# Edge layers of a fused GNN: f32 table rows, fetched rows added by VectorE, one-operand one-hots by column block

### What is the reference?

```python
def _egnn_conv(x, src, dst, edge_attr, W_msg, W_edge, W_root, b):
    msg = x[src] @ W_msg + edge_attr @ W_edge          # 53125 edges
    agg = jax.ops.segment_max(msg, dst, num_segments=x.shape[0])
    agg = jnp.where(jnp.isneginf(agg), 0.0, agg)
    return agg + x @ W_root + b
c1 = jax.nn.leaky_relu(_egnn_conv(X, src, dst, edge_attr, W1_msg, W1_edge, W1_root, b1))
c2 = jax.nn.leaky_relu(_egnn_conv(c1, src, dst, edge_attr, W2_msg, W2_edge, W2_root, b2))
```

### What does the change do?

The table in DRAM holds one f32 row of 96 in place of two f16 halves of 96. Fetched rows land in a buffer of their own. VectorE adds the PSUM sums to the fetched rows, two or three slots in one instruction, and scans those 11 slots from SBUF; the identity products are gone. The one-hots are laid out by table block j instead of by slot: one instruction compares the source slots of all 5 picked slots (640 columns) with the constant j, so 25 instructions per chunk with a single tensor operand. They are made two chunks ahead, each as TensorE has used the block's slice of the chunk between (`s_free`). TensorE goes block by block over all 5 slots, so a chunk's sums are all complete at its end. The f16 halves of the table for TensorE are made from the f32 table, in a step of their own, after it. Attributes and source rows are loaded two chunks ahead. The lent part of SBUF, saved and restored around the layers, grows from 13125 to 14721 columns. The numbers of fetched and picked slots stay.

```diff
@@ -28,14 +28,16 @@
-FETCHES = (3, 2, 3, 3)
-ROWS = sum(FETCHES)
-PICKS = CH - ROWS
-FIRST_ROW = [sum(FETCHES[:q]) for q in range(NQ)]
-FIRST_PICK = [sum(Q - f for f in FETCHES[:q]) for q in range(NQ + 1)]
-PICKED = [q * Q + i for q, f in enumerate(FETCHES) for i in range(f, Q)]
+FETCHES = ((3, 2, 3, 3), (3, 2, 3, 3))
+ROWS = max(sum(f) for f in FETCHES)
+FIRST_ROW = [[sum(fetches[:q]) for q in range(NQ)] for fetches in FETCHES]
+PICKED = [[q * Q + i for q, f in enumerate(fetches) for i in range(f, Q)] for fetches in FETCHES]
+PICKS = max(len(p) for p in PICKED)
+PICKED_ROWS = [len(p) * P for p in PICKED]
...
-LENT = 13125
+SLICES = 20
+LENT = 14721
@@ -66,7 +68,7 @@
-        y_d = [nc.dram_tensor(f"y_d{n}", [P * J, 2 * D], F16, kind="Internal").ap() for n in range(2)]
+        y_d = [nc.dram_tensor(f"y_d{n}", [P * J, D], F32, kind="Internal").ap() for n in range(2)]
@@ -151,10 +153,9 @@
-        gathered = HL32[:, 0:2 * ROWS * D].bitcast(F16).rearrange("p (z r c) -> p z r c", z=2, r=ROWS)
...
-        parts = G32.bitcast(F16).rearrange("p (j k d) -> p j k d", k=2, d=D)
@@ -170,13 +171,12 @@
-        pick = lent_columns(PICKS * J * P // 2).bitcast(F16).rearrange("p (a j e) -> p a j e", a=PICKS, j=J)
-        slot_id = lent_columns(J * P // 2).bitcast(F16).rearrange("p (j e) -> p j e", j=J)
+        pick = lent_columns(PICKS * J * P // 2).bitcast(F16).rearrange("p (j a e) -> p j a e", a=PICKS, j=J)
...
-        src_row = lent_columns(PICKS * P).bitcast(I32)
-        attr = lent_columns(Q * P)
-        ident16 = lent_columns(P // 2).bitcast(F16)
+        src_row = lent_columns(2 * PICKS * P).bitcast(I32).rearrange("p (z e) -> p z e", z=2)
+        attr = lent_columns(2 * Q * P).rearrange("p (z e) -> p z e", z=2)
+        gathered = lent_columns(2 * ROWS * D).rearrange("p (z r d) -> p z r d", z=2, r=ROWS)
@@ -389,9 +400,9 @@
                 with sp.Fori(0, NCH // 2) as it:
                     for z in range(2):
                         sp.wait_ge(s_amul, it * 2 + (n * NCH + z + 1))
-                        load_attr(bass.ds(it * (2 * P) + (z + 1) * P, P))
-                        sp.wait_ge(s_own, it * 2 + (n * NCH + z + 2))
-                        load_src(bass.ds(it * (2 * PICKS * P) + (z + 2) * PICKS * P, PICKS * P))
+                        load_attr(z, bass.ds(it * (2 * P) + (z + 2) * P, P))
+                        sp.wait_ge(s_own, it * 2 + (n * NCH + z + 3))
+                        load_src(z, bass.ds(it * PAIR_ROWS + 2 * PAIR_ROWS + z * PICKED_ROWS[0], PICKED_ROWS[z]))
                         store(it, z, 0)
                         store(it, z, 1)
                 if n == 0:
@@ -482,9 +495,7 @@
-            pool.iota(slot_id, [[1, J], [0, P]], base=0, channel_multiplier=0, allow_small_or_imprecise_dtypes=True)
             pool.iota(first_node, [[0, 1]], base=0, channel_multiplier=-J, allow_small_or_imprecise_dtypes=True)
-            pool.tensor_copy(ident16, ident[:, :])
             pool.memset(all_ones, 1.0).then_inc(s_pickc, 1)
@@ -495,12 +506,12 @@
                         pool.wait_ge(s_idx, it * 2 + (n * NCH + z + 1))
 
                         for q in range(NQ):
-                            pool.wait_ge(s_msg, it * (2 * NQ) + (n * NCH * NQ + z * NQ + q + 1))
+                            pool.wait_ge(s_scan, it * (2 * CH) + (SCANNED + n * T + (z - 2) * CH + (q + 1) * Q))
 
                             pool.sem_inc(s_turn, 1)
-                            for i in range(FETCHES[q]):
+                            for i in range(FETCHES[z][q]):
                                 t = q * Q + i
-                                gather(gathered[:, z, FIRST_ROW[q] + i, :], y_d[n], idx_ring[:, z, t:t + 1]
+                                gather(gathered[:, z, FIRST_ROW[z][q] + i, :], y_d[n], idx_ring[:, z, t:t + 1]
                                        ).then_inc(s_gat[z][q], 16)
 
                 for h in range(2):
@@ -659,35 +670,27 @@
                     for z in range(2):
                         bank = PS[4 * z:4 * z + NQ]
 
-                        pe.wait_ge(s_attr, it * 32 + 16 * (n * NCH + z + 1))
+                        pe.wait_ge(s_attr[z], it * 16 + 16 * (n * (NCH // 2) + 1))
                         pe.wait_ge(s_scan, it * (2 * CH) + (SCANNED + n * T + (z - 1) * CH))
                         for i in range(Q):
                             for q in range(NQ):
                                 rows = slice(q * DE, (q + 1) * DE)
-                                mm = pe.matmul(bank[q][:, i * D:(i + 1) * D], attr[rows, i * P:(i + 1) * P],
+                                mm = pe.matmul(bank[q][:, i * D:(i + 1) * D], attr[rows, z, i * P:(i + 1) * P],
                                                wattr[rows, 1, :], start=(i == 0), stop=False)
                         mm.then_inc(s_amul, 1)
-                        for q in range(NQ):
-                            f = FETCHES[q]
-                            for i in range(f, Q):
-                                a = FIRST_PICK[q] + i - f
-                                pe.wait_ge(s_pick, it * (2 * PICKS) + ((n * NCH + z) * PICKS + a + 1))
-                                for j in range(J):
-                                    for k in range(2):
-                                        pe.matmul(bank[q][:, i * D:(i + 1) * D], pick[:, a, j, :], parts[:, j, k, :],
-                                                  start=False, stop=False)
-                            pe.wait_ge(s_gat[z][q], it * (16 * f) + 16 * f * (n * (NCH // 2) + 1))
-                            for k in range(2):
-                                mm = pe.matmul(bank[q][:, 0:f * D], ident16,
-                                               gathered[:, z, FIRST_ROW[q]:FIRST_ROW[q] + f, k * D:(k + 1) * D],
-                                               start=False, stop=(k == 1))
-                            mm.then_inc(s_msg, 1)
+                        for j in range(J):
+                            pe.wait_ge(s_pick, it * (2 * J) + ((n * NCH + z) * J + j + 1))
+                            for a, t in enumerate(PICKED[z]):
+                                q, i = divmod(t, Q)
+                                for k in range(2):
+                                    mm = pe.matmul(bank[q][:, i * D:(i + 1) * D], pick[:, j, a, :], parts[:, j, k, :],
+                                                   start=False, stop=(j == J - 1 and k == 1 and i == Q - 1))
+                            mm.then_inc(s_free, 1)
                 pe.wait_ge(s_scan, SCANNED + (n + 1) * T)
                 pe.transpose(PS[6][0:D, 0:P], running[:, CH - 1, :], ident[:, :]).then_inc(s_lastT, 1)
                 pe.wait_ge(s_carry, n + 1)
@@ -789,21 +790,31 @@
                 with act.Fori(0, NCH // 2) as it:
                     for z in range(2):
 
+                        act.wait_ge(s_pick, it * (2 * J) + J * (n * NCH + z + 1))
+                        own(z, it * 16 + 16 * (n * (NCH // 2) + 2))
+
                         for q in range(NQ):
-                            f = FETCHES[q]
+                            f = FETCHES[z][q]
                             act.wait_ge(s_gat[z][q], it * (16 * f) + 16 * f * (n * (NCH // 2) + 1))
                         index(z, bass.ds(it * (2 * CH) + (z + 2) * CH, CH))
 
-                        act.wait_ge(s_pick, it * (2 * PICKS) + PICKS * (n * NCH + z + 1))
-                        own(z, it * 32 + 16 * (n * NCH + z + 3))
...
+
+            def high_part(n, g):
+
+                if n == 0:
+                    act.wait_ge(s_dep, group_done(2, g))
+                else:
+                    if g >= 3:
+                        act.wait_ge(s_table_v, g - 2)
+                act.activation(group(parts, g)[:, :, 0, :], group(G, g), ACT.Copy).then_inc(s_high2, 1)
@@ -874,9 +889,12 @@
-            for g in range(NG):
-                act.activation(group(parts, g)[:, :, 0, :], PS[g][:, 0:GR * D].rearrange("p (j d) -> p j d", d=D),
-                               ACT.Copy, scale=table_scale[:, 3:4]).then_inc(s_part1, 1)
+            for g in range(3):
+                act.activation(group(G, g), PS[g][:, 0:GR * D].rearrange("p (j d) -> p j d", d=D),
+                               ACT.Copy, scale=table_scale[:, 3:4]).then_inc(s_table_a, 1)
+            act.wait_ge(s_table_a, 3)
+            for g in range(NG):
+                high_part(1, g)
             edges(1)
@@ -958,44 +976,72 @@
-            def one_hots(z, a, first, last):
-
-                return dve.tensor_tensor(
-                    pick[:, a, first:last, :],
-                    own_slot[:, z, a, :].unsqueeze(1).to_broadcast([P, last - first, P]),
-                    slot_id[:, first:last, :], ALU.is_equal)
+            def one_hots(z, j):
+
+                picks = len(PICKED[z])
+                return dve.tensor_scalar(pick[:, j, 0:picks, :].rearrange("p a e -> p (a e)"),
+                                         own_slot[:, z, 0:picks, :].rearrange("p a e -> p (a e)"), float(j), None,
```

(185 more changed lines are left out.)

12 lines of the change are left out of this document (4 added, 8 removed).

### Where does the old version spend its time?

The page is one execution under the profiler, slowest core; times in us unless marked ns, Lnnn a source line. Parts: engine busy times, 40 slices in busy tenths (PEclk is TensorE's granted clock), DMA queues, the critical chain, the costliest instruction groups (busy, mean ns, idle before and its releaser), DMA issues.

```text
span 1506.8 us, 49118 instructions
## 1 busy us (share of the span) xinstructions
PE 1217.7 (81%) x20221; PEld 1146.5 (76%) x20221; DVE 1069.6 (71%) x2491; ACT 243.9 (16%) x545; POOL 714.3 (47%) x674
## 2 busy tenths in 40 slices
PE   1089989868989888998479898999899339879898
PEld 0078889658879788888368888888788339879898
DVE  7699735559888988889328888788888684663322
ACT  0477541320000000000130000000000010000201
POOL 4400000037777777777547777777777540000000
PEclk9999989959999999999659999999999769999999
DMA  5300050014444444434223444444443440000000
GB/s 131 102 2 1 10 213 8 30 51 127 129 119 134 118 136 117 136 113 133 60 70 110 119 134 119 134 119 131 123 133 110 140 147 2 2 1 1 1 8 27
DMA packets 58800, 131.88 MB, mean 88 GB/s; under 512 B 16636, under 2 KB 19181, under 8 KB 57709
## 3 DMA queue, kind: packets, MB, share of 16 engines
q1 hardware_dynamic: 36860, 94.01, 18.3%
q0 software_dynamic: 21872, 36.91, 11.7%
HBM read 78.65 MB, written 52.21 MB: 87 GB/s over the span
## 4 chain that ended last, share of the span: by engine, by line
POOL 33%; PE 29%; issue 15%; DVE 11%; DMA 9%; ACT 1%; POOLq 1%; SPq 0%; DVEq 0%; ACTq 0%
POOL HL L442 31%; PE psall L616 17%; DMA HL<-y_d,idx_ring 7%; PE psall L652 4%; DVE X L1165 3%; DVE X L1164 3%; PE psall L683 2%; POOL A L442 2%; PE psall L633 2%; PE psall L547 1%; PE psall L687 1%; DVE G L920 1%; DMA A<-dst_rows,weights 1%; ACT XT L774 1%; PE psall L558 1%
## 5 line engine op out<-in xcount | busy, mean ns | idle before, releaser
L442 POOL DMA_INDIRECT HL<-y_d,idx_ring x572 | 622.1, 1088 | 226.3 <-issue 224.2
L683 PE MATMUL psall<-G,A 128*128 128x96 f16 x13000 | 617.9, 211 | 0.0
L683 PEld LDWEIGHTS psall<-G,A 128*128 128x128 f16 x13000 | 601.4, 101 | 10.9 <-issue 1.2
L967 DVE TENSOR_TENSOR A<-A 128x768 f16<-128x768 f16 (+3 forms) x837 | 566.9, 678 | 0.0
L986 DVE SCALAR_TENSOR_TENSOR A<-A,reset,psall 128x96 f32<-128x96 f32 x832 | 253.3, 304 | 117.8 <-PE psall L687 110.1
L616 PE MATMUL psall<-HL,A 128*128 128x192 f16 x3125 | 268.3, 250 | 56.1 <-DMA A<-lent_d 40.6
L616 PEld LDWEIGHTS psall<-HL,A 128*128 128x128 f16 x3125 | 266.7, 139 | 57.0 <-DMA A<-lent_d 40.9
L951 DVE TENSOR_REDUCE G<-psall 128x96 f32<-128x192 f32 x125 | 43.4, 356 | 163.8 <-PE psall L616 162.8
L687 PE MATMUL psall<-HL,A 128*128 128x288 f16 (+1 forms) x416 | 82.5, 280 | 85.1 <-DMA HL<-y_d,idx_ring 83.1
L801 ACT ACTIVATE idx_ring<-src_i 128x16 int32 (+1 forms) x54 | 11.5, 215 | 758.3 <-DMA HL<-y_d,idx_ring 758.3
L687 PEld LDWEIGHTS psall<-HL,A 128*128 128x128 f16 x416 | 26.3, 98 | 99.7 <-DMA HL<-y_d,idx_ring 98.0
(11 more groups left out here) (190 smaller groups left out, 695.7 us busy)
## 6 DMA issues: line engine op xcount, KB each, us to landing
run_d<-A SPq DMA_DIRECT2D x104, 384.0 KB
A<-in_src_t SPq DMA_DIRECT2D x54, 320.0 KB
A<-in_edge_attr SPq DMA_DIRECT2D x53, 256.0 KB
HL<-y_d,idx_ring POOLq DMA_INDIRECT x572
lent_d<-A SPq DMA_DIRECT2D x1, 6562.5 KB, 22.3
A<-lent_d SPq DMA_DIRECT2D x5, 1312.5 KB, 5.7
X<-in_x SPq DMA_DIRECT2D x2, 1200.0 KB, 6.1
y_d<-G SPq DMA_DIRECT2D x10, 240.0 KB, 2.0
```

Of the source, the lines that this page charges most:

```text
L442: return pool.indirect_dma_start(out=dest, out_offset=None, in_=table, in_offset=bass.IndirectOffsetOnAxis(ap=index, axis=0))
L683: pe.matmul(bank[q][:, i * D:(i + 1) * D], pick[:, a, j, :], parts[:, j, k, :], start=False, stop=False)
L967: return dve.tensor_tensor(pick[:, a, first:last, :], own_slot[:, z, a, :].unsqueeze(1).to_broadcast([P, last - first, P]), slot_id[:, fir ...
```

### What were the times without the change?

| | kernel before |
|---|---|
| device time, median of 3 | 1512.51 us |
| the profiled execution: its time / its span | 1508.66 / 1506.8 us |
| TensorE (PE) busy | 1217.7 us (81%) |
| VectorE (DVE) busy | 1069.6 us (71%) |
| GpSimd (POOL) busy | 714.3 us (47%) |
| ScalarE (ACT) busy | 243.9 us (16%) |
| granted TensorE clock, mean share of full | 0.918 |
| chain that ended last: POOL / PE / issue / DVE / DMA | 33 / 29 / 15 / 11 / 9% |

### Faster or slower?

The kernel now needs 4.9% less time.

The change took the kernel from 1512.11 us (median of 4 runs, 1510.73 to 1516.15) to 1438.3 us (median of 4, 1434.8 to 1442.46): a ratio of 0.951, 95% interval 0.948 to 0.954. The gain of 73.8 us is twice the forecast 35, and more than the 54 us (50 + 5 - 1) that the terms of the prediction add up to at most.

A forecast was written before the change was run, and what follows sets the result against it. GpSimd's fetches bound the edge loops; 34 to 50 us from shorter fetches plus 0 to 5 at layer starts and ends, less about 1 for the restore, made 35 us less likeliest: 1477 us, or 1535 if VectorE became the bound.

The forecast's parts named there:

- the 54 us (50 + 5 - 1): Whole kernel: at most 50 us from shorter fetches, 5 from layer starts and ends, less about 1 for the larger restore.
- GpSimd is the bound, TensorE and VectorE have slack: Edge loops: GpSimd starts a fetch every 1.37 us, 15.07 us per chunk; TensorE needs 13.6 and VectorE 12.9.
- The excess of a fetch over 0.945 us comes from the compares: Edge loops: fetches average 1.088 us; the excess of 0.14 us was put down to VectorE's two-operand f16 compares.
- 0.06 to 0.09 us less on each fetch, 34 to 50 us in all: Edge loops: fetches wait behind shorter, rarer VectorE instructions, saving 0.7 to 1.0 us per chunk.
- Starts and ends of the layers give 0 to 5 us: Starts and ends of the layers: a further gain of 0 to 5 us.
- VectorE as the new bound, if the compares run at 0.4 us: Edge loops: VectorE's 45 instructions per chunk with semaphore waits need 15.5 us or more, making 1535 us; no chance given.

### Why the prediction had the mechanism right and the size wrong

**The main cause.** GpSimd's indirect fetches of table rows set the pace of the edge loops, and a fetch that begins inside one of VectorE's f16 compares waits for it to end. Compares with one operand in place of two are short enough that the fetches run at nearly their shortest time: 0.978 us on average against 1.088, with 0.94 the shortest, 62.5 us in all. With one-operand compares alone put into the kernel before (its one-hots then hold wrong values) it took 1442.6 us, and the full change 1438.3, against 1512 to 1513 before: 70 of the 74 us.

**GpSimd is the bound, TensorE and VectorE have slack: right.** In both kernels fetches follow each other with 0.3 us between. The rest of the change, with the 82.5 us of identity products that TensorE lost and the rearrangement of rows, slices and buffers, is left with about 4 us, and not in the loops: from the first to the last fetch of the two layers it is 728.6 us with the compares alone and 731.4 with the full change. With the rearrangement but two-operand compares the kernel took 1566.1 us, 53 more than before: up to 7 compares then follow each other with no scan between, and 46 fetches that began there took 2.7 to 3.4 us. The rearrangement is what makes compares with one constant give the right one-hots; by itself, in this one run, it costs.

**The excess of a fetch over 0.945 us comes from the compares: right.** In the kernel before, 332 fetches began more than 0.03 us into a compare with over 0.10 us of it left. All but one ended 0.80 to 0.85 us behind that compare's end, and they hold 81.7 of the 84.4 us by which all fetches exceed 0.94 us. I had laid it on compares with two operands. The runs say time in flight: two-operand compares of one block (0.23 us) left the mean fetch at 0.948 us and the kernel at 1424.4; one-operand compares made as long as the old ones (0.56 and 0.98 us) held fetches up even more, 1.202 us and 1582.7.

**"0.06 to 0.09 us less on each fetch, 34 to 50 us in all": the step that failed.** It was 0.110 us less, 62.5 us in all. I had made the wait smaller in proportion to the compares' share of the time. Two things shrank at once. The fetches that were caught in a compare fell from 332 to 114, and the wait of a caught one from 0.246 to 0.164 us (0.129 without one fetch of 5.1 us ahead of the first loop). That a shorter compare leaves less to wait for could be foreseen. That so few are caught could not be read from the durations: had fetches begun at random, I estimate from the two traces 330 caught before and 190 after (572 times the share of the loops' 793 and 731 us in which a compare is over 0.03 us in and has over 0.10 us left). Before it fits. After, 206 fetches began in the first 0.03 us of a compare and slipped in, so the moments at which they begin are not random, and what sets them no run shows.

A rule that I fitted afterwards is not shown either: that the wait grows with the square of a compare's length. Half the sum of the squares of the times from start to start, over the length of a chunk, is (12 x 0.47² + 4 x 0.9²) / 2 / 15.3 = 0.19 us per fetch before, and 0.05 for 25 compares of 0.24 us in 14.1 us; the ratio is 3.8, and the excess over 0.94 us fell from 0.148 to 0.038 us, a ratio of 3.9. But the sizes are about 30% too large, and the other runs miss it: the same sum gives 0.08 us for one-operand compares alone (measured 0.034), 0.19 for those with twice the columns (0.262), and 0.12 for the changed kernel with two-operand compares (0.257).

**"Starts and ends of the layers give 0 to 5 us": too low, and partly not the change's.** The first fetch of layer 1 began 8.1 us earlier in the profiled run, the one of layer 2 gained 2.6 us more, the tail 1.3. Of the 8.1, 3.6 us were there before the table rows were made, behind adjacency products that the change hardly touches; TensorE's granted clock from 200 to 250 us was 0.94 before and 1.00 after. Kernels with the first part of before began to fetch at 319.8, 323.2 and 325.2 us, the changed one with two-operand compares at 319.8. So a few us of this move from run to run.

**VectorE as the new bound, if the compares run at 0.4 us: it did not come.** The compares took 0.34 us each, VectorE was busy 84 of 100 us, and the fetches still followed each other with 0.3 us between. The price set on this was off by a little: 52 chunks times 0.5 us added to 1512 make 1538 us, not 1535.

The Trainium skill, SBUF — State Buffer, section "SBUF: two separate sides", says that VectorE and GpSimd share a pair of ports, locked by whichever instruction comes first, and that descriptors of transfers issued by GpSimd can't be written while VectorE runs a 2-port mode. The traces agree in kind: a fetch caught in a compare ended 0.82 us behind its end, one that began with the compare wasn't held up and the compare took longer (0.37 us against 0.315), and of the 135 fetches of the changed kernel that began in an operation with an operand in PSUM none took over 1.00 us. It also says that an instruction with two SBUF inputs blocks only a GpSimd instruction that reads SBUF. Here the two-operand f16 compares held up 97% of the fetches that met them, and the f32 scans with both inputs in SBUF hold a fetch too: of the 31 that began more than 0.03 us into one with over 0.10 us left, six took 1.00 to 1.04 us and ended 0.82 us behind the scan. That costs little, 1 us in all, since a scan lasts 0.31 us. A fetch takes its indices from SBUF, so this does not contradict the page, but no run here tells which access waits.

### What carries over to other kernels?

Where GpSimd's indirect transfers set the pace, read their duration against the shortest in the same trace, and see what VectorE does at the moment when the long ones begin: a busy engine off the bound can be what stretches it. To price such a wait, count in the trace how many transfers begin well inside such an instruction and what is then left of it. The share of busy time alone made the gain too small here (34 to 50 us against 62.5), because shorter instructions are both met less often and leave less to wait for. Allow a wide range: when in the instruction a transfer begins decides whether it waits, and that moved with every change (332 caught, then 114, 106, 378 and 54). Change the one property in the old kernel, even if its output is then useless, before crediting a rearrangement: here one instruction form brought 70 of 74 us. And look at the instructions that follow each other with nothing between: seven two-operand compares in a row held a fetch for 2.7 to 3.4 us, start to end.

### What did the runs show of the hardware?

- An indirect fetch of 128 rows of 384 bytes takes 0.94 us on GpSimd and 0.30 us to the next, wherever nothing holds it up.
- A fetch that begins more than 0.03 us into an f16 compare, with over 0.10 us of it left, ends 0.80 to 0.85 us behind that compare's end: 331 of 332 with two operands in the kernel before, 113 of 114 with one operand in the changed one. One that begins with the compare (up to 0.05 us ahead of it before, in its first 0.03 us after) isn't held up: 64 of 66, and 205 of 206.
- Compares that follow each other can hold a fetch until the last of them ends: 5.08 us behind 25 one-operand ones at 0.239 us each, 9.24 us behind 25 two-operand ones (10.15 us in all), 2.7 to 3.4 us for 46 of the 50 that began in runs of 7 two-operand ones. In runs of 7 one-operand compares, as close together, the fetches took 1.1 us at most: 47 of 50 began in the first 0.012 us of a compare, and the other three waited for one compare only.
- F32 scans with both tensors in SBUF hold a fetch up too (1.00 to 1.04 us for 6 of 31); none of the 135 that began in an operation with an operand in PSUM took over 1.00 us.
- The hold-up goes both ways: a one-operand compare of 640 columns took 0.31 us where it was free, 0.34 on average, 0.37 with a fetch beginning in its first 0.03 us, and up to 0.58 at worst.
- A one-operand f16 compare of 1536 columns (0.564 us) takes about as long as a two-operand one of 768 (0.550).
